# Cross-attention: half of the PSUM copies of the transposed weights move from VectorE to ScalarE

## The diff under test

ScalarE gets a third part in the attention, `transposed`, that copies the transposed weights of pairs 1, 3, 5 and 7; VectorE's part keeps pairs 0, 2, 4 and 6. TensorE waits for the engine that made the copy. The new part's offset is 4.9, and `SHIFT` has no entry for `act.transposed`, so 0 is added.

```diff
+        PTE = ["sa.dve", "sa.act"]
...
-                yield from merge("act", weights(), outs())
+                def transposed():
+                    for m in range(1, NH // 2, 2):
+                        yield t_sa(m) + 4.9
+                        act.wait_ge(*at("sa.pe", "pt", m))
+                        if m >= 2:
+                            act.wait_ge(*at("sa.pe", "o", m - 2))
+                        s.activation(pT4[:, m % 2, :], PTB[m % 2][:, :], ACT.Copy).then_inc(*sig("sa.act", "pT", m))
+
+                yield from merge("act", weights(), outs(), transposed())
                 table(SILU)
...
                         pe.wait_ge(*at("sa.pool", "pn", j, 1))
                         if j >= 2:
-                            pe.wait_ge(*at("sa.dve", "pT", j - 2))
+                            pe.wait_ge(*at(PTE[j % 2], "pT", j - 2))
...
                         yield t_sa(m) + 5.6
-                        pe.wait_ge(*at("sa.dve", "pT", m))
+                        pe.wait_ge(*at(PTE[m % 2], "pT", m))
                         if m:
                             pe.wait_ge(*at("sa.act", "oe", m - 1))
...
                 def weights():
-                    for m in range(NH // 2):
+                    for m in range(0, NH // 2, 2):
                         yield t_sa(m) + 4.8
                         dve.wait_ge(*at("sa.pe", "pt", m))
```

## What the kernel has to compute

```python
x = x + jnp.tanh(g_ffn[1]) * _L1_ffn_ref(_layernorm(x), ...)            # stage s3
x = x + jnp.tanh(g_xattn[2]) * _L2_xattn_ref(_layernorm(x), ctx, ...)   # stages s4 and sa
x = x + jnp.tanh(g_ffn[2]) * _L2_ffn_ref(_layernorm(x), ...)            # stage s5
...
def _L2_xattn_ref(hidden_states, encoder_hidden_states, Wq, Wk, Wv, Wo, gq, gk):
    q = rmsnorm((hidden_states @ Wq).reshape(B, Sq, H, D), gq)
    k = rmsnorm((encoder_hidden_states @ Wk).reshape(B, Skv, H, D), gk)
    v = (encoder_hidden_states @ Wv).reshape(B, Skv, H, D)
    scores = jnp.einsum('bqhd,bkhd->bhqk', q, k) * scale
    attn = jax.nn.softmax(scores, axis=-1)
    out = jnp.einsum('bhqk,bkhd->bqhd', attn, v)
    return out.reshape(B, Sq, H * D) @ Wo
```

## Where the time went without the edit

| | us |
|---|---|
| kernel before, median | 252.73 |
| kernel before, lowest | 252.02 |
| the profiled execution | 252.58 |
| its span on the slowest core (7) | 250.9 |
| spans of the eight cores | 248.8 to 250.9 |
| stage `sa` on core 7, from the first transposes of weights to the residual | 192.3 to 214.1 |

### Profiler output for the unedited kernel

One profiled execution on the slowest core, in us unless ns is written; L12 is line 12 of the kernel. 1 busy time (PEld: TensorE's weight loads), 2 busy tenths in 40 slices (PEclk: granted clock), 3 DMA queues, 4 the chain that ended last, 5 costly groups with the idle time before them and its releaser, 6 DMA issues. The chain is left out here.

```text
span 250.9 us, 2983 instructions; the slowest of 8 cores (248.8 to 250.9 us)
## 1 busy us (share of the span) xinstructions
PE 195.1 (78%) x920; PEld 133.6 (53%) x920; DVE 176.6 (70%) x397; ACT 146.8 (59%) x324; POOL 91.7 (37%) x110
## 2 busy tenths in 40 slices
PE   8973287767599999993566769698999999585593
PEld 2441222223488788862533428536986899232292
DVE  4639999998827341648998975599789963656633
ACT  8298867787757354570326587859537553157442
POOL 4122947750100221444337443097578461000100
PEclk9996579999659999997558999999999999959978
DMA  6999920001997444230040000000019200000000
GB/s 150 304 339 340 323 89 5 0 0 69 275 309 266 128 127 125 78 152 1 3 167 1 0 0 3 0 0 0 4 42 278 99 3 0 0 3 0 1 0 21
DMA packets 4783, 23.24 MB, mean 93 GB/s; under 512 B 536, under 2 KB 664, under 8 KB 3104
## 3 DMA queue, kind: packets, MB, share of 16 engines
q1 hardware_dynamic: 4768, 23.06, 28.8%
HBM read 22.93 MB, written 0.13 MB: 92 GB/s over the span
## 5 line engine op out<-in xcount | busy, mean ns | idle before, releaser
L900 PE MATMUL bk<-hAT,ringT 128*128 128x256 f32 x112 | 28.7, 406 | 0.0
L476 POOL TENSOR_TENSOR ssm<-ssm 128x512 f32<-128x512 f32 x16 | 21.5, 1349 | 12.2 <-ACT ssm L729 12.1
L900 PEld LDWEIGHTS bk<-hAT,ringT 128*128 128x128 f32 x112 | 23.0, 207 | 3.5
L1583 DVE TENSOR_TENSOR t<-th,bk 128x256 f32<-128x256 f32 x19 | 8.0, 419 | 23.0 <-ACT th L769 23.0
L900 PE MATMUL bk<-busy 128*128 128x512 bf16 x75 | 23.1, 458 | 1.2 <-DVE busy L1373 1.2
L900 PE MATMUL bk<-ringT,ar 128*128 128x256 f32 x88 | 22.5, 381 | 0.1
L490 POOL TENSOR_TENSOR ar<-t,ar 128x256 f32<-128x256 f32 x11 | 8.9, 815 | 37.1 <-ACT ar L761 20.0
L900 PE MATMUL bk<-ssm,ident 128*128 128x512 f32 x34 | 19.1, 655 | 1.6 <-DVE ssm L1565 1.6
L1560 DVE TENSOR_TENSOR_SCAN ssm<-bk,ssm 128x512 f32<-128x512 f32 x16 | 19.3, 1208 | 0.0
L900 PE MATMUL bk<-ar,hAT 96*128 96x512 bf16 (+1 forms) x24 | 8.8, 454 | 11.9 <-DVE ssm L1565 7.6
L900 PE MATMUL bk<-stage,lead 128*128 128x512 f32 x32 | 17.4, 655 | 0.0
(11 more groups left out here) (331 smaller groups left out, 525.3 us busy)
## 6 DMA issues: line engine op xcount, KB each, us to landing
ringT<-in_w SPq DMA_DIRECT2D x14, 384.0 KB, 3.2
ssm<-in_wq SPq DMA_DIRECT2D x1, 2048.0 KB, 13.8
ringT<-in_wo SPq DMA_DIRECT2D x1, 2048.0 KB, 10.9
kT<-in_q3u SPq DMA_DIRECT2D x1, 1024.0 KB, 8.0
stage<-in_q7g SPq DMA_DIRECT2D x1, 1024.0 KB, 11.5
stage<-in_q7u SPq DMA_DIRECT2D x1, 1024.0 KB, 13.6
kT<-in_q3g SPq DMA_DIRECT2D x1, 1024.0 KB, 17.6
val<-in_q3d SPq DMA_DIRECT2D x1, 1024.0 KB, 20.1
```

The lines of the kernel that those rows point to most:

```text
L476: g.tensor_tensor(two(ssm_u[:, n % NU, :]), bcs[:, n % NB, :].unsqueeze(1).broadcast_to([P, 2, S]), sdu[:, :, :], ALU.mult).then_inc(*sig( ...
L900: return t_.matmul(dst, lhsT, rhs, start=start, stop=stop, skip_group_check=True)
L1583: v.tensor_tensor(out2, th[:, c % 2, :], bank[:, S:], ALU.mult).then_inc(*sig(K, "t2", c))
```

## Timing with the edit

Change in run time: +3.3%.

The changed kernel takes 260.73 us (median; 260.42 to 261.00) where the kernel before takes 252.73: 1.033 times as long, with a 95% interval of 1.029 to 1.038. That is 8.0 us more. The profiled execution took 261.0 us, and its slowest core was core 2 with a span of 259.3 us. In some executions of every kernel here, some cores are granted a lower clock and the time is longer (one of three executions of the kernel before took 272.65 us); the ratios leave these out.

A forecast was written before the change was run, and what follows sets the result against it. TensorE carries the late attention stage, but waits through ScalarE's in-order queue decide: 2.45 us each at pairs 3 and 5, 1.25 at pair 7, 0.5 early, together 6.7 on 252.7, giving 259.4 us, range 256.5 to 262.8.

The forecast's parts named there:

- The chain of waits: Attention, pair 3: copy, exponentials and output copy come between its transposes and pair 2's products, 2.9 us against 0.44.
- Three terms: Attention, later odd pairs: 2.45 us more at pair 3, the same at pair 5, 1.25 at pair 7.
- The early term: Attention, pair 1's copy: the exponentials of pairs 3 and 4 slip a little behind it, 0.5 us.
- The clock: TensorE in the attention: gaps may lower its granted clock of 1.00, which would add time; no size given.
- The next stage: After the attention: it starts on this stage's sum, so all 6.7 us of delay reach the end.
- The sum: Attention stage: the delays at pairs 1, 3, 5 and 7 together make 6.7 us, giving 259.4 us.
- The prediction's rival: Early attention: slack in the queue, VectorE's relief up to 2.7 us, end near 251.5; within 2% 0.13, faster 0.02.

## Review

### Why the prediction was right, and where it missed

**The main cause.** The change made the kernel slower, 260.7 us against 252.7, because ScalarE, which runs its queue in order, now waits at four places for TensorE's transposes, ahead of work that was ready: the exponentials of pair m+2 and the output copy of pair m-2. TensorE's next products wait for that output copy. With the wait alone put into ScalarE's queue, and VectorE still making all eight copies, the kernel took 257.5 us and the attention stage 5.36 us more. With all four copies on ScalarE but behind those two neighbours, the stage took 0.19 us more than before, where the change as made costs it 8.96. The time that the moved work takes on ScalarE is not the cause; its place in the queue is. Taking it out of VectorE's queue had a smaller cost of its own, 0.67 us at the start of the next stage, told below.

**The chain of waits, as forecast.** The prediction said that the copy, the exponentials and the output copy would come to lie between pair 3's transposes and pair 2's products, 2.9 us in place of 0.44. In the changed kernel it is 2.75 us, and the timeline shows the three in that order, with TensorE idle for 2.14 us until the output copy. The Trainium skill, "PSUM — Partial Sum Buffer", section "Engine vs sequencer instructions", states that the queues of ScalarE, VectorE and GpSimd are strict FIFO. The trace agrees: ScalarE was idle for the 3.11 us up to 201.71, before the copy of pair 3, while all that its next exponentials (pair 5) needed was there from 198.61 on, the maxima (L1821) and the end of pair 2's transposes, which free their buffer (L1293). From the timeline of the changed kernel, core 2:

```profile
197.52 0.16 DVE L1821 SCALAR_TENSOR_TENSOR nb<-mx,rq 128x2 f32<-128x2 f32 x1
...
198.01 0.60 PE L1293 MATMUL bk<-ident,ar 128*128 128x128 f32 x4
```

**Three terms held.** For pairs 3 and 5 the prediction had 2.45 us more each, and 2.31 and 2.32 were measured. For pair 7, which has no exponentials behind it, it had 1.25, and 1.22 was measured. With the copy placed behind the exponentials and ahead of the output copy, so that only the output copy waits for it, each of the three cost 1.2 us; the exponentials are the other 1.1 at pairs 3 and 5.

**The early term was mis-sized.** The prediction let the exponentials of pairs 3 and 4 slip "a little" behind the copy of pair 1 and put 0.5 us on it without a working; the trace shows 1.25. The exponentials of pair 3 begin at 194.91 where they began at 192.96, 1.95 us later. Pair 6's scores need their bank, and they stand in TensorE's queue ahead of pair 0's products:

```profile
194.41 0.60 ACT L862 ACTIVATE ar<-bk 128x512 f32<-128x512 f32 x1 [1.81 <-PE bk L1293]
...
194.91 0.56 ACT L845 ACTIVATE ar<-bk,nb,rq 128x256 f32<-128x256 f32 x1
...
196.16 1.13 PE L909 MATMUL bk<-kT,ssm 128*128 128x256 f32 x4 [1.78 <-ACT ar L845]
```

(Timeline of the changed kernel, core 2.) TensorE was idle for 1.78 us until those exponentials were done, and these scores began at 196.16 in place of 194.21. Of these 1.95 us, 0.7 are made up again by pair 3's transposes, so 1.25 remain.

**The clock was named and not priced.** The prediction said that gaps on TensorE might lower its granted clock, and added nothing to the sum. In the changed kernel the granted clock was 1.00 up to the first long pause, then 0.70 for 5.7 us and 0.50 in the middle of it, and the way from pair 2's products to pair 5's transposes took 5.68 us in place of 3.96: 1.7 us. With the pauses filled by constant products it took 4.03 us at a clock of 1.00, and the stage was 1.63 us shorter, so the clock's fall hung on the pauses. The Trainium skill, "TensorE: Matmul & The Clock Gate", section "What's actually happening", says that the clock depends on how busy TensorE has been recently, and names two states, 1.2 and 2.4 GHz; the trace agrees, with 0.50 in a stretch of 2.7 us and 1.00 from 192 to 203.8 and from 209.5 on.

**The next stage: a step that was wrong.** The prediction let the stage's delay reach the end unchanged, as the next stage starts on this stage's sum. It followed ScalarE's queue and not VectorE's. There the residual update stands right behind the last copy of transposed weights, and with pair 7's copy gone, two instructions of the weight quantisation (222.98 to 223.85) have come between the residual and the next stage's layer norm. It starts 1.19 us after the residual in place of 0.52, 0.67 us later. All kernels with four copies on VectorE show this, also the one with ScalarE's copies behind their neighbours; with all eight copies back on VectorE and only the wait left in ScalarE's queue, it was 0.52 again.

**The sum.** On cores that start the stage at the same moment the stage grew by 1.25 (early) + 2.31 + 2.32 (pairs 3 and 5) + 1.22 (pair 7) + 1.72 (clock) + 0.14 (the rest) = 8.96 us. The forecast was 6.7. The later layer norm adds 0.67. From the layer norm to the end the kernel was 1.23 us shorter (35.53 against 36.76), at a higher granted clock in its last 25 us (0.97 against 0.90). That makes 8.4 us between the two spans; between the medians it is 8.0. The measured 260.7 us lies within the stated 256.5 to 262.8. That the forecast of 259.4 came within 1.3 us is in part luck: the early term, the clock and the layer norm were 0.75, 1.72 and 0.67 us too low, and the 1.23 us given back, which the prediction did not have either, hid a part of them.

**The relief of VectorE bought nothing.** The prediction's rival was that 2.7 us of copies taken off VectorE would shorten the early stretch, where VectorE is busy nearly all the time. With the copies on ScalarE behind those two neighbours, where this relief stands alone, the way from pair 0's transposes to pair 3's took 7.57 us against 7.56.

### What to carry to other kernels

Moving work to an idle engine also puts a wait into its queue: price that wait by what stands behind it and who waits for that, not by the moved instruction's own length. Here 0.60 us of copying held up 1.2 us of exponentials and a 0.38 us copy that TensorE needed; placed behind them it cost the stage 0.19 us in all. Look at the queue that the work leaves as well: what stood behind it moves up past work of other stages, and here two instructions of such work came to stand ahead of the next stage's first, for 0.67 us. When a moved piece waits for the newest event in a pipeline, it belongs behind every piece that serves an older one.

### What the runs showed of the hardware

An idle time of TensorE of 2.14 us, after an earlier one of 1.78, was followed by a granted clock of 0.50, on all eight cores; the next one of 2.14 us, ahead of pair 4's products, was not (1.00 from 209.5 to 222). With idle times of up to 1.66 us in the later pairs (only the wait in ScalarE's queue, no copy) or 1.05 us (the copy behind the exponentials, ahead of the output copy), the transposes kept their 0.60 us throughout the stage. Filling the two pauses with nine products each kept the clock at 1.00 there and saved 1.63 us in the stage, but the part behind the residual, with the same instructions in the same order, took 38.2 us in place of 36.7, at a granted clock of 0.87 in place of 0.97 in its last 25 to 27 us. What was saved in one stage was lost behind it, and the whole time did not move measurably. Whether the one brings the other was not tested. It does not follow from the stage's clock alone: with only the wait in ScalarE's queue, the clock in the stage stayed up too, and the part from the layer norm to the end took 36.2 us, against 37.0 with the pauses filled and 35.5 in the changed kernel.

Four cores of one execution, with the copies behind both neighbours, had a granted clock of 0.81 from 192 to 213 us, with transposes of 0.70 us in place of 0.60. That is neither 0.50 nor 1.00; what sets it was not tested.
